# Routed experts: rows gathered in 24 dense tiles instead of 32 padded pairs, with a shorter pipeline of pairs

## What was changed

Slots are packed densely: a turn's 8 pairs have 16 x 48 = 768 slots, and these are gathered in 6 tiles of 128 rows instead of 8 tiles of 112. Four pairs use three tiles. A third transpose for each tile turns the 64 weights too, and a small matmul of two columns of the identity picks the two experts' weights into PSUM beside gate and up. The pairs of TensorE's loop are one step apart rather than three, in the order rows, hidden, gate and up, down. The scatters stay 32, as they were.

```diff
-BEHIND = 3
+BEHIND = 1
+TILES = RING * 2 * CAP // P
@@ GpSimd
+                def gather(t):
+                    pool.indirect_dma_start(xg[:, t, :], None, zrows[:, :],
+                                            bass.IndirectOffsetOnAxis(ap=src_ring[:, t:t + 1], axis=0),
+                                            bounds_check=N - 1, oob_is_err=False).then_inc(gathered[t], 16)
...
-                            if not last:
-                                gather(k)
+                            if not last and k % 4 < 3:
+                                gather(k // 4 * 3 + k % 4)
@@ ScalarE
-                    act.activation(xgT[:, j % 2], bank[:, j % 2, 0:KB * P].rearrange("p (k m) -> p k m", k=KB),
+                    if j % 4 == 3:
+                        return
+                    t = j // 4 * 3 + j % 4
+                    act.wait_ge(S["xt_done"], tiles_to(turn, layer, j))
+                    act.activation(xgT[:, :, PAD + t % 3 * P:PAD + (t % 3 + 1) * P],
+                                   bank[:, t % 2, 0:(KB + 1) * P].rearrange("p (k m) -> p k m", k=KB + 1),
                                    ACT.Copy).then_inc(S["xgT_ready"], 1)
...
-                pair_steps(act.Fori, layer, ((0, rows), (1, gate), (2, hidden)))
+                pair_steps(act.Fori, layer, ((0, rows), (1, hidden), (0, gate)))
@@ TensorE
                 def rows(turn, j, slot, n):
+                    if j % 4 == 3:
+                        return
+                    t = j // 4 * 3 + j % 4
+                    pe.wait_ge(gathered[t], turn * 16 + 16 * (layer * TURNS + 1))
                     for kb in range(KB):
+                        pe.transpose(bank[:, t % 2, kb * P:(kb + 1) * P], xg[:, t, kb * P:(kb + 1) * P], ident_s[:])
+                    pe.transpose(bank[0:E, t % 2, KB * P:(KB + 1) * P], xg[:, t, D:ROW], ident_s[:])\
+                      .then_inc(S["xt_done"], 1)
...
                 def gate_up(turn, j, slot, n):
+                    pe.wait_ge(S["xgT_ready"], tiles_to(turn, layer, j))
...
+                    pe.matmul(bank[0:USED, 2 + j % 2, 2 * F:2 * F + 2], xgT[0:E, KB, at:at + USED],
+                              ident_s[0:E, bass.ds(turn * (2 * RING) + 2 * j, 2)], start=True, stop=True)\
+                      .then_inc(S["gu_done"], 1)
...
-                pair_steps(pe.Fori, layer, ((0, rows), (1, gate_up), (2, hidden), (3, down)))
+                pair_steps(pe.Fori, layer, ((0, rows), (1, hidden), (0, gate_up), (1, down)))
@@ VectorE
-                        w = xg[rows, slot, bass.ds(turn * (2 * RING) + (D + 2 * j + e), 1)]
+                                                        scalar=bank[lo:hi, 2 + j % 2, 2 * F + e:2 * F + e + 1],
...
-                pair_steps(dve.Fori, layer, ((1, hidden), (3, rows_out)))
+                pair_steps(dve.Fori, layer, ((0, hidden), (1, rows_out)))
```

More of the change, by code:

```diff
@@ L37 @@
 TURNS = PAIRS // RING
-BEHIND = 3
-FIRST = RING - BEHIND
+BEHIND = 1
+TILES = RING * 2 * CAP // P
+WIDE = TILES // 2 * P
+PAD = SLOT - CAP
+FIRST = 5
 WZ = E + 2 * F
@@ L52, in build @@
 def build(nc, x, cols, wkvr, wo, wkey, wval, wcr, w3, gnorm, wz, bias, ws_down,
-          w_gu, w_down, ident, causal, blocks, countdown, parity, pairsel, slots, out, zrows, zturned, acc):
+          w_gu, w_down, ident, causal, blocks, countdown, marks, pairsel, slots, out, zrows, zturned, acc):
     with ExitStack() as ctx:
@@ L66, in build @@
         blocks_s = sb("blocks_s", [P, 256])
-        parity_s = sb("parity_s", [E, 2])
+        marks_s = sb("marks_s", [E, 2 + 2 * GROUPS])
         pairsel_s = sb("pairsel_s", [E, PAIRS])
@@ L140, in build @@
         wgu_last = take(RING, 2 * KB * 2 * F)
-        xg = take(RING, ROW)
-        pair_temps = take(2 * KB * P + 4 * F + 2 * P)
+        xg = take(TILES, ROW)
+        pair_temps = take((KB + 1) * (PAD + WIDE) + 4 * F + 2 * P)
         slot_out = take(RING, D)
@@ L148, in build @@
         take = carve(pair_temps)
-        xgT = take(2, KB, P)
+        xgT = take(KB + 1, PAD + WIDE)
         sg2 = take(2, F)
@@ L197, in build @@
         bias_z = sb("bias_z", [P, SUB])
-        spread = sb("spread", [E, P])
+        wide_spread = key[:, CAP:CAP + WIDE]
+        pair_spread = key[:, CAP + WIDE:CAP + WIDE + P]
         tokf = sb("tokf", [P, PAIRS])
         empty = var
-        src_idx = sb("src_idx", [P, PAIRS], U32)
+        src_idx = sb("src_idx", [P, TURNS * TILES], U32)
         dst_idx = sb("dst_idx", [P, PAIRS], U32)
-        src_ring = sb("src_ring", [P, RING], U32)
+        src_ring = sb("src_ring", [P, TILES], U32)
         dst_ring = sb("dst_ring", [P, RING], U32)
@@ L222, in build @@
         wt_loaded = [sem(f"wt_loaded{k}") for k in range(RING)]
-        gathered = [sem(f"gathered{k}") for k in range(RING)]
+        gathered = [sem(f"gathered{t}") for t in range(TILES)]
         scattered = [sem(f"scattered{k}") for k in range(RING)]
@@ L232, in build @@
         KEY_BANKS = (6, 4, 6, 4)
-        TOK_BANK = 5
+        TOK_BANK, SLOT_BANK = 5, 4
         GATES, FIRST_GATES = ((0, 6), (1, 7), (2, 7), (3, 5)), ((2, 0), (3, 1), (0, 6), (1, 7))
@@ L296, in _ @@
             for dst, src in ((wz_s, wz), (wsd_s, ws_down), (bias_s, bias),
-                             (countdown_s, countdown), (parity_s, parity), (pairsel_s, pairsel),
+                             (countdown_s, countdown), (marks_s, marks), (pairsel_s, pairsel),
                              (slots_s, slots), (causal_s, causal), (blocks_s, blocks), (gnorm_s, gnorm)):
@@ L437, in _, with tiles_to @@
             sp.wait_ge(S["fin_stored"], 16 * (SEQS + 1))
+        PAIR_ROWS = (0, 0, SLOT), (1, SLOT, USED)
+        def tiles_to(turn, layer, j):
+            return turn * TILES + (layer * TURNS * TILES + j // 4 * 3 + min(j % 4, 2) + 1)
         def steps(fori, step):
@@ L532, in experts @@
                 pool.wait_ge(S["src_ready"], layer + 1)
-                for k in range(RING):
-                    gather(k)
+                for t in range(TILES):
+                    gather(t)
                 pool.wait_ge(S["yb_stored"], 16 * SEQS * (layer + 1) + 16)
@@ L698, in rows @@
                 def rows(turn, j, slot, n):
-                    act.wait_ge(S["xt_done"], n)
-                    act.activation(xgT[:, j % 2], bank[:, j % 2, 0:KB * P].rearrange("p (k m) -> p k m", k=KB),
+                    if j % 4 == 3:
[4 more added lines that the diff above has]
+                                   bank[:, t % 2, 0:(KB + 1) * P].rearrange("p (k m) -> p k m", k=KB + 1),
                                    ACT.Copy).then_inc(S["xgT_ready"], 1)
@@ L704, in gate @@
                     act.wait_ge(S["gu_done"], n)
-                    act.activation(sg2[:, j % 2], bank[:, 2 + j % 2, 0:F], ACT.Silu).then_inc(S["sg2_ready"], 1)
+                    act.activation(sg2[0:USED, j % 2], bank[0:USED, 2 + j % 2, 0:F], ACT.Silu).then_inc(S["sg2_ready"], 1)
                 def hidden(turn, j, slot, n):
                     act.wait_ge(S["ht_done"], n)
-                    act.activation(h2T[0:F, j % 2], bank[0:F, 4 + j % 2, 0:P], ACT.Copy).then_inc(S["h2T_slots"], 1)
+                    act.activation(h2T[0:F, j % 2, 0:USED], bank[0:F, 4 + j % 2, 0:USED], ACT.Copy)\
+                       .then_inc(S["h2T_slots"], 1)
                 shared(layer)
-                pair_steps(act.Fori, layer, ((0, rows), (1, gate), (2, hidden)))
+                pair_steps(act.Fori, layer, ((0, rows), (1, hidden), (0, gate)))
             def rows_turned(b):
@@ L960, in experts @@
                 pe.wait_ge(S["sh_up_ready"], SEQS * (layer + 1))
-                pe.wait_ge(S["spread_ready"], layer + 1)
-                pe.matmul(bank[:, TOK_BANK, 0:PAIRS], spread[:], pairsel_s[:], start=True, stop=True).then_inc(S["tok_done"], 1)
+                pe.wait_ge(S["spread_ready"], layer * 2 + 1)
+                for u in range(WIDE // P):
+                    last = pe.matmul(bank[:, TOK_BANK, u * GROUPS:(u + 1) * GROUPS], wide_spread[:, u * P:(u + 1) * P],
+                                     marks_s[:, 2 + GROUPS:2 + 2 * GROUPS], start=True, stop=True)
+                last.then_inc(S["tok_done"], 1)
+                pe.wait_ge(S["spread_ready"], layer * 2 + 2)
+                pe.matmul(bank[:, SLOT_BANK, 0:PAIRS], pair_spread, pairsel_s[:], start=True, stop=True)\
+                    .then_inc(S["tok_done"], 1)
                 shared_turn(layer, 3)
@@ L979, in rows @@
                 def rows(turn, j, slot, n):
-                    pe.wait_ge(gathered[slot], turn * 16 + 16 * (layer * TURNS + 1 + j // RING))
+                    if j % 4 == 3:
+                        return
+                    t = j // 4 * 3 + j % 4
+                    pe.wait_ge(gathered[t], turn * 16 + 16 * (layer * TURNS + 1))
                     pe.sem_inc(S["gated"], 1)
                     for kb in range(KB):
-                        last = pe.transpose(bank[:, j % 2, kb * P:(kb + 1) * P], xg[:, slot, kb * P:(kb + 1) * P],
```

(79 more changed lines are left out.)

## What the kernel has to compute

```python
E, K, H, F = (64, 6, 256, 96)             # 64 experts, 6 for each token
CAP = 2 * (256 * K // E)                  # 48 slots for each expert
topk_w, topk_ids = _grouped_topk(logits, bias)
buf = jnp.zeros((E, CAP + 1, H)).at[se, slot].set(x[tok])[:, :CAP]
h = silu(einsum('ech,ehf->ecf', buf, w_gate)) * einsum('ech,ehf->ecf', buf, w_up)
out = einsum('ecf,efh->ech', h, w_down)
gathered = out[se, minimum(pos, CAP - 1)] * valid[:, None]
y = segment_sum(gathered * w, tok)        # w: the token's weight for that expert
```

## Where the time went without the edit

| What | Value |
|---|---|
| median of 3 runs | 782.84 us (779.79 to 786.04) |
| profiled execution, its own time | 780.15 us |
| its span | 778.3 us |
| TensorE busy | 646.2 us (83%) |
| VectorE, ScalarE, GpSimd busy | 458.1, 298.5, 249.8 us |
| first gather to last scatter's issue, first expert layer | 264.69 to about 374 us |
| ScalarE: copy of a pair's turned rows (L700), Silu (L705) | 383 ns, 250 ns |
| VectorE: product with up and weight (L1488), two for each pair | 313 ns each |

### Profiler output for the unedited kernel

The page is one execution under the profiler, slowest core; times in us unless marked ns, Lnnn a source line. Parts: engine busy times, 40 slices in busy tenths (PEclk is TensorE's granted clock), DMA queues, the critical chain, the costliest instruction groups (busy, mean ns, idle before and its releaser), DMA issues.

```text
span 778.3 us, 11220 instructions
## 1 busy us (share of the span) xinstructions
PE 646.2 (83%) x3188; PEld 406.6 (52%) x3188; DVE 458.1 (59%) x1454; ACT 298.5 (38%) x817; POOL 249.8 (32%) x194
## 2 busy tenths in 40 slices
PE   2779999999998798997299999999998679889800
PEld 1335846747577543443147657567677664334300
DVE  5352788888867552345363657977947864233316
ACT  1436265164335442231034357265464544232200
POOL 0102012002002467786141402222212227777720
PEclk9979999999999895579599999999999999575755
DMA  9993010100179838844595011310000984884469
GB/s 312 368 306 108 18 38 34 54 1 34 55 268 354 251 84 216 204 61 55 136 297 152 1 55 36 107 54 34 28 28 19 382 259 106 214 215 58 62 203 356
DMA packets 68366, 109.36 MB, mean 141 GB/s; under 512 B 7368, under 2 KB 46775, under 8 KB 67808
## 3 DMA queue, kind: packets, MB, share of 16 engines
q1 hardware_dynamic: 51392, 88.11, 34.4%
q0 software_dynamic: 11264, 12.31, 10.3%
q10 hardware_dynamic: 5664, 8.39, 3.0%
HBM read 77.35 MB, written 35.65 MB: 145 GB/s over the span
## 4 chain that ended last, share of the span: by engine, by line
PE 47%; DVE 19%; DMA 11%; issue 8%; DVEq 6%; ACT 4%; POOL 3%; ACTq 0%; POOLq 0%; SPq 0%
PE bank L838 11%; PE bank L830 9%; PE bank L1020 6%; PE bank L994 5%; DMA acc<-arena,dst_ring 5%; PE bank L1010 3%; PE bank L1132 3%; DMA arena<-zrows,src_ring 3%; DVE firsts L1305 3%; DMA arena<-acc 3%; PE bank L983 2%; DVEq L1309 2%; POOL arena L494 2%; PE bank L1128 2%; PE bank L1002 1%
## 5 line engine op out<-in xcount | busy, mean ns | idle before, releaser
L838 PE MATMUL bank<-wregion,arena 128*128 128x256 f32 x512 | 114.8, 384 | 3.3 <-DVE arena L1389 2.2
L830 PE MATMUL bank<-arena,wregion 128*128 128x512 f32 x224 | 103.7, 618 | 7.3 <-DVE arena L1206 4.4
L838 PEld LDWEIGHTS bank<-wregion,arena 128*128 128x128 f32 x512 | 98.0, 192 | 20.5 <-issue 3.3
L500 POOL DMA_INDIRECT acc<-arena,dst_ring x64 | 95.1, 1486 | 33.3 <-issue 18.1
L1488 DVE SCALAR_TENSOR_TENSOR arena<-arena,bank 64x96 f32<-64x96 f32 x128 | 40.1, 313 | 110.8 <-ACT arena L705 101.7
L1020 PE MATMUL bank<-wregion,arena 128*128 128x512 f32 x192 | 88.2, 606 | 1.8 <-ACT arena L718 1.4
L494 POOL DMA_INDIRECT arena<-zrows,src_ring x64 | 64.5, 1007 | 36.5 <-issue 22.0
L830 PEld LDWEIGHTS bank<-arena,wregion 128*128 128x128 f32 x224 | 43.3, 198 | 60.3 <-issue 48.9
L1020 PEld LDWEIGHTS bank<-wregion,arena 128*128 128x128 f32 x192 | 35.8, 194 | 42.0 <-issue 35.7
L561 POOL TENSOR_TENSOR arena<-arena 128x512 f32<-128x512 f32 x16 | 21.0, 1312 | 107.4 <-ACT arena L784 107.4
L700 ACT ACTIVATE arena<-bank 128x256 f32<-128x256 f32 x64 | 24.5, 383 | 73.2 <-PE bank L983 73.2
(11 more groups left out here) (194 smaller groups left out, 1135.0 us busy)
## 6 DMA issues: line engine op xcount, KB each, us to landing
wgu_ring<-w_gu SPq DMA_DIRECT2D x38, 384.0 KB, 4.1
arena<-w_gu SPq DMA_DIRECT2D x26, 384.0 KB, 8.2
acc<-zero SPq DMA_DIRECT2D x4, 2304.0 KB, 17.0
arena<-acc SPq DMA_DIRECT2D x18, 512.0 KB, 7.3
wdn_ring<-w_down SPq DMA_DIRECT2D x38, 192.0 KB, 5.7
zrows<-zW SPq DMA_DIRECT2D x8, 640.0 KB, 3.8
arena<-w_down SPq DMA_DIRECT2D x26, 192.0 KB, 4.9
acc<-ybuf SPq DMA_DIRECT2D x8, 512.0 KB, 3.0
```

The lines of the kernel that those rows point to most:

```text
L500: pool.indirect_dma_start(a[:, :], bass.IndirectOffsetOnAxis(ap=dst_ring[0:USED, k:k + 1], axis=0), slot_out[0:USED, k, :], None, bounds_c ...
L830: last = pe.matmul(bank[:, dst + m, :], w[:, kb, at + m * P:at + (m + 1) * P], src[:, kb, :], start=(kb == 0), stop=(kb == KB - 1))
L838: last = pe.matmul(bank[:, dst + s // 2, (s % 2) * D:(s % 2 + 1) * D], lhs(s, kb), w[:, kb, :], start=(kb == 0), stop=(kb == blocks_in - 1))
```

## On the chip

New time over old: 1.094, so slower.

The changed kernel takes 856.08 us, the median of four runs (853.09 to 859.22), against 782.24 us before: a ratio of 1.094, 95% interval 1.0869 to 1.101. It is 74 us slower, and lies above the range.

A forecast was written before the change was run, and what follows sets the result against it. GpSimd was taken to bound the expert loops at 2.77 us a pair after 3.10, saving 9 us a layer, 18 in both; full clock throughout gives 764 us, some stretches at half make 769 us likeliest, range 752 to 806 us.

The forecast's parts named there:

- GpSimd's gathers and scatters set the pace before: Expert loops before the change: GpSimd sets the end, gathers and scatters taking 3.10 us a pair almost without a gap.
- The new price of issuing them: GpSimd in the expert loops: with two of eight gathers removed each turn, 2.77 us a pair.
- TensorE would manage 2.5 us a pair at full clock: Expert loops, one-step pipeline: TensorE estimated at 2.5 us a pair at full clock, 4.0 at half, under GpSimd's 2.77.
- The step that failed: TensorE's clock in the expert loops: no long stop, so full clock held a little likelier than not; throughout gives 764 us.
- the long stop at the gathers: TensorE before the change catches up with the gathers, stops (1.29 us busy in 290 to 294), and drops to 0.50.
- The other side: Expert layers: short waits keep the clock at 0.50, TensorE sets 4.0 us a pair, about 803 us; slower by over 1%: 0.32.
- 0.25 us had been set for it and the third transpose together: TensorE's added work: 18 transposes for 16 a turn and a small matmul each pair, 0.25 us more at low clock.
- the 128 us for 32 pairs: Slow case, each layer: 32 pairs at TensorE's 4.0 us take 128 us in place of about 112.
- a shorter tail: Slow case, each layer's end: a shorter tail of scatters is taken off, leaving some 10 us more a layer.
- The gain: Both expert layers: fewer gathers and an earlier start save 9 us a layer, 18 us in both.
- the 8 us: GpSimd, the three turns that still gather: 24 x 0.33 = 8 us saved a layer.
- the one or two us of an earlier start: Start of each expert layer: starting one or two us sooner, with fewer gathers ahead of the first scatter.

## Looking back

### Why the prediction was wrong

The main cause: with the pipeline of pairs one step deep TensorE waits about 0.4 us, in three steps of four, for ScalarE's copy of the rows that it has just turned, and with these waits its clock, once at 0.50, stayed there through both expert layers; a pair then takes 4.24 us on TensorE, where GpSimd had needed 3.1 us before, and the kernel takes 856.1 us. With the depth of three put back alone it took 777.8 us. With two transposes that nobody reads put into the wait, and nothing taken away, it took 782.6 us, and the clock was 1.00 in most of both layers. The low clock makes the added work dear: with the one step kept and the turning of the weights left out, a pair took 3.39 us, still at 0.50, and the kernel 797.9 us. Why the clock stays at 0.50 in one kernel with such waits and comes back in another is open: the kernel before, made one step deep, waits 0.35 us in every step, got its clock back once in each layer and took 790.2 us.

- That GpSimd's gathers and scatters set the pace before, 3.10 us a pair, held: the first layer's first 24 scatters took 75.0 us to the 25th, 3.13 us each. The new price of issuing them held too, where nothing else stopped GpSimd: 2.77 us was forecast, and with three steps in the pipeline it issued four pairs' worth in 11.22 us, 2.81 us a pair; a gather of 128 rows takes 1.06 us where one of 112 took 1.01 us.
- That TensorE would manage 2.5 us a pair at full clock, and so stay under GpSimd, is not shown. With the waits filled it took 11.38 us for four pairs at 1.00, 2.84 us a pair with the two added transposes; it waited 0.18 to 0.67 us a step for VectorE's products and not for the gathers. The kernel before, made one step deep, took 2.4 us a step at 1.00 where no gather held it up; it turns no weights.
- The step that failed is the clock. The prediction said that the long stop at the gathers, which took the clock before, would go, and that the clock would then more likely hold than not. The stop did go, but the clock was lost elsewhere: at the first pairs, where in the second layer TensorE waited 2.01 us for VectorE, whose first product waits for the store of the shared expert's rows (688 to 690 us, clock 0.62, then 0.50). And once lost, it did not return in either layer, where in the kernel before it had returned four times, after 5 to 42 us of steps without a pause.
- The other side was named, short waits that keep the clock at 0.50, but priced at 803 us, 53 us too low. A pair was put at 4.0 us and took 4.24: the small matmul alone costs 0.46 us at the low clock, where 0.25 us had been set for it and the third transpose together, and with the longer copy all that turns the weights costs 0.85 us (4.24 against 3.39 us). The small matmul moves two columns, but loads 112 columns of weights twice, and the loads take 0.45 us. And the 128 us for 32 pairs were set against 112 us, with a shorter tail taken off, for some 10 us a layer; the layer in fact took 107.9 us before and 145.9 us after. The 128 us are for the pairs alone: 32 x 4.24 = 136 us, and 8.2 us from the first gather to the first pair's gate and up come ahead of them.
- The gain was mis-sized too. With the dense gathers alone (three steps, weights left out) the kernel took 774.5 us, 7 us less than before, where 18 us had been forecast. From the first layer's first scatter to its 25th it took 72.5 us there and 75.0 us before, 2.5 us less in place of the 8 us. The same stretch took 73.0 us with the waits filled and the clock at 1.00 in nearly all of it, so the clock at 1.00 did not bring the forecast gain there either. With three steps and the weights kept, GpSimd waited 7.0 us in the first layer for earlier scatters to land, where it had waited 1.4 us: part of the time that fewer gathers free goes back as such waits. With three steps the first scatter came 14.5 and 16.2 us after the first gather in the two layers, against 15.9 and 14.0 us before, so the one or two us of an earlier start did not come in sum.

The Trainium skill, "TensorE: Matmul & The Clock Gate", section "Loop structure matters more than you think", says: "Whether your matmuls stay warm is determined by **your loop nest**". The runs agree: the same work in two orders of stages took 777.8 and 856.1 us, with a mean granted clock of 0.903 and 0.798 in the profiled executions.

The Trainium skill, "TensorE: Matmul & The Clock Gate", section "LDWEIGHTS (loading the stationary operand)", says that a load's time goes by its columns and not by its rows. The trace of the changed kernel does not show it: at the low clock the small matmul's two loads of 64 rows and 112 columns took 0.45 us, and the two loads of 128 rows and 128 columns that turn a tile's rows 0.29 us. No run here varied the rows alone.

### What to carry to other kernels

Before shortening a pipeline on TensorE, look for what each stage will wait on in the step that is left, and price the whole stage at both levels of the clock: here waits of 0.4 us decided between about 3.0 us a pair (73.0 us for 24, waits filled) and 4.24 us. When a profile shows a stage at 0.50 whose steps have a short wait in them, put work into the wait, by order of the stages or even work that nobody reads, and see whether the clock returns. That takes a line or two of code, and gave back 74 us here; where the clock returns, the wait had a part in holding it down. Work added to an engine that is not the bottleneck is cheap only as long as that engine stays ahead of the bottleneck: turning the weights cost 3 us with three steps (777.8 against 774.5 us) and 58 us with one (856.1 against 797.9 us).

### What the runs showed of the hardware that was not expected

- Short waits that go with a low clock that stays do not take a full clock away. In the kernel with two transposes in the wait, TensorE waits 0.18 or 0.67 us a step for VectorE and runs at 1.00 from about 281 to 365 us; in the changed kernel it waits 0.39 to 0.49 us in three steps of four and stays at 0.50 from about 272 to 410 us.
- More work made the kernel faster: 64 x 2 transposes without a reader, 782.6 us instead of 856.1 us.
- When a low clock comes back is not settled. The kernel before, made one step deep, waits 0.35 us in every step at the low clock; it got its clock back after some 27 us in the first layer and 17 us in the second, lost it again in both, and then stayed at 0.50 to the end of the layer. The kernel with dense gathers, one step and no weights, with waits of 0.25 to 0.39 us, stayed at 0.50 through both layers of its profiled execution. No run here tells these two apart.
